# Three dummy matmuls ahead of every expand step instead of the first and last only

## What was changed

It takes away the condition on the batch, so that `keep_busy(3, ...)` is issued in each of the eight `expand` calls and not only in those of batches 0 and 7.

```diff
             def expand(b):
                 w.wait_ge("cT", 2 * b - 2)
-                if b == 0 or b == last:
-                    keep_busy(3, 2 + 2 * (b % 2))
+                keep_busy(3, 2 + 2 * (b % 2))
                 w.wait_ge("tT", b + 1)
                 w.wait_ge(f"in{b}", 32)
```

## What the kernel has to compute

```python
# layer 0: cond, then ffn
t = einsum('bsd,brd->bsr', x, lora_A[ids])            # rank 16
c = einsum('bsr,bdr->bsd', t, lora_B[ids]) + lang_embed[ids][:, None, :]
scale = sigmoid(clip_x) * max(abs(c)) / 127           # one number for all of c
xq = clip(round(c / scale), -128, 127) * scale
gate = einsum('bsh,ih->bsi', xq, wq(w_gate)); up = einsum('bsh,ih->bsi', xq, wq(w_up))
h = fake_quant(silu(gate) * up)                       # again one scale for all of h
x = x + einsum('bsi,hi->bsh', h, wq(w_down))
# layer 1: adapter with layer norm, then 9 experts, top 2 per token
x = x + moe(cond1(x))
```

## Where the time went without the edit

| | before |
|---|---|
| median of three runs | 644.61 us |
| lowest, highest | 642.82, 646.86 us |
| profiled execution: its own time | 642.82 us |
| profiled execution: span | 641.1 us |
| mean granted TensorE clock | 0.973 of full speed |
| TensorE busy | 588.4 us (92%) |
| VectorE busy | 496.8 us (77%) |
| ScalarE busy | 438.4 us (68%) |
| GpSimd busy | 446.2 us (70%) |

### Profiler output for the unedited kernel

How to read it: one execution, slowest core, us unless ns; L and a number is a source line. 1 busy time by engine, 2 the same in 40 slices (tenths; PEclk the granted TensorE clock), 3 DMA queues, 4 the chain that set the end, 5 groups by cost and what they waited for, 6 DMA issues and landing times.

```text
span 641.1 us, 15452 instructions
## 1 busy us (share of the span) xinstructions
PE 588.4 (92%) x4356; PEld 405.2 (63%) x4356; DVE 496.8 (77%) x1309; ACT 438.4 (68%) x744; POOL 446.2 (70%) x596
## 2 busy tenths in 40 slices
PE   7989989998974579999999999999999999999995
PEld 2343337766752356777777777777677777777773
DVE  5789984888987888988988888888776666666653
ACT  3869987988835557778777878777664555555542
POOL 4136640477857986888877888878888777777654
PEclk8989999999996798999999999999999999999998
DMA  8622002274539048999999999976888998988772
GB/s 268 216 68 74 1 1 83 82 227 136 186 116 312 16 120 192 213 172 226 181 178 180 176 164 192 201 120 111 162 171 128 149 140 140 142 140 141 132 102 34
DMA packets 164066, 92.88 MB, mean 145 GB/s; under 512 B 121476, under 2 KB 156948, under 8 KB 163988
## 3 DMA queue, kind: packets, MB, share of 16 engines
q1 hardware_dynamic: 149284, 72.31, 51.0%
q0 software_dynamic: 14080, 19.54, 19.2%
q10 hardware_dynamic: 624, 0.03, 0.1%
HBM read 44.68 MB, written 18.40 MB: 98 GB/s over the span
## 4 chain that ended last, share of the span: by engine, by line
PE 55%; DVE 16%; ACT 9%; issue 7%; POOL 6%; DMA 5%; SPq 1%; POOLq 0%; DVEq 0%; ACTq 0%
PE ps L710 30%; PE ps L761 16%; POOL big L1698 3%; DVE big L1568 2%; DMA small<-in_xT 2%; DMA small<-small 1%; DVE small L1210 1%; PE ps L560 1%; PE ps L565 1%; PE ps L584 1%; DVE big L1407 1%; ACT small L1048 1%; ACT big L912 1%; PE ps L656 1%; PE ps L689 1%
## 5 line engine op out<-in xcount | busy, mean ns | idle before, releaser
L710 PE MATMUL ps<-big,small 128*128 x1608 | 251.9, 313 | 2.6 <-ACT small L993 2.0
L710 PEld LDWEIGHTS ps<-big,small 128*128 128x128 f16 x1608 | 156.9, 98 | 81.3 <-issue 5.0
L1749 POOL DMA_INDIRECT out<-small x67 | 107.4, 1603 | 64.8 <-DVE small L1535 60.8
L761 PE MATMUL ps<-big,small 128*128 x1105 | 131.3, 273 | 0.6 <-DMA small<-small 0.6
L761 PEld LDWEIGHTS ps<-big,small 128*128 128x128 f16 x1105 | 106.4, 98 | 14.7 <-issue 0.7
L999 ACT ACTIVATE small<-small 128x704 f16<-128x704 f32 x67 | 52.6, 786 | 71.7 <-DVE small L1510 71.0
L1526 DVE SCALAR_TENSOR_TENSOR small<-small 128x64 f16<-128x64 f32 (+1 forms) x134 | 72.7, 584 | 28.8 <-ACT small L1003 28.8
L1717 POOL DMA_INDIRECT small<-rows,small x67 | 77.8, 1162 | 11.0 <-issue 10.8
L1003 ACT ACTIVATE small<-small 128x704 f16<-128x704 f32 x67 | 59.1, 882 | 28.2 <-DVE small L1520 28.2
L1510 DVE SCALAR_TENSOR_TENSOR small<-ps,small 128x704 f32<-128x704 f32 x67 | 63.5, 948 | 18.7 <-PE ps L710 17.2
L1725 POOL TENSOR_SCALAR small<-small 128x1 f32<-128x1 f32 x67 | 69.7, 1040 | 0.0
(11 more groups left out here) (261 smaller groups left out, 1029.5 us busy)
## 6 DMA issues: line engine op xcount, KB each, us to landing
big<-in_Wg SPq DMA_DIRECT2D x8, 704.0 KB, 4.6
big<-in_Wu SPq DMA_DIRECT2D x8, 704.0 KB, 8.3
big<-in_Wd SPq DMA_DIRECT2D x8, 640.0 KB, 6.4
rows<-small SPq DMA_DIRECT2D x8, 518.0 KB, 5.0
big<-in_xT SPq DMA_DIRECT2D x8, 512.0 KB, 7.0
small<-in_xT SPq DMA_DIRECT2D x16, 256.0 KB, 4.6
out<-big SPq DMA_DIRECT2D x16, 256.0 KB, 4.2
small<-small SPq DMA_TRANSPOSE x92, 3.7
```

Of the source, the lines that this page charges most:

```text
L710: m = e.matmul(ps[:, 2 * j + h, 0:352], xsT_(t)[:, 2 * xp + k, :], bigh[:, bass.ds(o + (4 * j + 2 * wp + k) * I + 352 * h, 352)], start=(n ...
L761: m = e.matmul(ps[:, 7, 0:H], hTE_(t)[:, hc_, :], bigh[:, bass.ds(o + 8 * I + (6 * wp + c) * H, H)], start=(n == 0), stop=(n == len(terms) ...
L1749: e.indirect_dma_start(out=out[:, :], out_offset=bass.IndirectOffsetOnAxis(ap=IT[:, t:t + 1], axis=0), in_=yw_(t), in_offset=None, compute ...
```

## On the chip

New time over old: 1.0057, so slower.

| | before | after |
|---|---|---|
| median | 644.9 us (9 runs) | 648.24 us (9 runs) |
| lowest, highest | 642.82, 646.86 us | 647.53, 649.86 us |
| ratio, 95% interval | | 1.0057 (1.0041 to 1.0074) |
| profiled execution: its own time | 642.82 us | 646.54 us |
| profiled execution: span | 641.1 us | 644.9 us |

The medians lie 3.3 us apart, the interval allows 2.6 to 4.8 us, and the spans of the two profiled executions differ by 3.8 us.

What follows compares the result with a forecast made beforehand. The prediction took TensorE to pace the serial first 35 us, with 18 added dummy matmuls delaying everything behind. 6 x 0.75 = 4.5 us, taken as 4.3: 644.6 + 4.3 = 648.9 us, range 645.5 to 652.0.

Steps and rivals of the forecast that it cites:

- TensorE's queue sets the pace of the first 35 us: Serial stage before the scale: TensorE has no idle time in the 2.06 us between expands; ScalarE, close behind, does not delay it.
- 6 x 0.75 = 4.5 us: Expands of the six other batches: three dummy matmuls each cost 0.75 us, as ahead of the last expand; 4.5 us in all.
- some tenths are hidden behind TensorE's waits for ScalarE's copies: In the first stage: some tenths may hide where TensorE would have waited for ScalarE's copies, so 4.3 us is taken.
- the delay passes whole into everything behind it: From last expand through maximum and spread to the scale: the delay passes whole, and later stages shift rigidly.
- nothing is gained through the clock: In the first stage: granted clock already 1.00; the fall to 0.58 at 38 to 40 us follows idle time left unfilled.
- The way to the other side, 643 us through stretches of low clock that fall elsewhere,: Later stages: low-clock stretches shift onto idle time instead of matmuls, giving back the 4.3 us and 2 more, for 643 us.

## Afterwards

### Why the prediction was right

The kernel became 3.3 us slower because 18 added dummy matmuls stand ahead of real work in TensorE's queue while TensorE sets the pace: the step from batch to batch grew from 2.06 to 2.81 us, and the first scale came 4.12 us later.

**Forecast: TensorE's queue sets the pace of the first 35 us.** Right. From one batch's expand to the next, 2.06 us before the change became 2.81 us with three dummy matmuls of 512 columns, 3.45 us with six and 2.33 us with three of 128 columns. Nothing absorbed any of it from batch 2 to batch 6. That ScalarE is almost as busy there (2.92 of 3.00 us from 23 to 26 us) did not matter: with the added dummy matmuls ahead of batches 1 to 3 alone, and ahead of 4 to 6 alone, each of the batches that can be compared paid the same 0.75 us.

**Forecast: 6 x 0.75 = 4.5 us, of which some tenths are hidden behind TensorE's waits for ScalarE's copies, so 4.3 us.** The mechanism and the 4.5 us held: the spread of the maxima, which the scale waits for, came 4.12 us later in the profiled execution. The tenths that were taken off had another cause than the forecast gave, and that they were there at all was luck. They lie ahead of batch 1: before the change the profiled execution had a granted clock of 0.66 from 8 to 13 us and reached that expand at 15.94 us by working without a pause; after it the clock was 1.00, TensorE then waited 1.06 us for the input of batch 2, and the expand came at 16.30 us. Of the eight kernels profiled four had the low clock there (0.66 to 0.68) and four had 1.00, with and without added dummy matmuls. In the six that waited for that input it arrived between 14.5 and 15.3 us, so a few tenths of us differ from execution to execution whatever the change. From that expand on the offset grew by 3.76 us, 5 x 0.75.

The price of 0.75 us was read from the three dummy matmuls that already stood ahead of the last batch. For the six other batches it held in full. For the last batch itself it is more than removing them gives back: with no dummy matmul in any expand the distance from the expand of batch 1 to the spread shrank by 0.43 us, and TensorE's wait for VectorE ahead of the spread grew from 0.80 to 1.17 us.

**Forecast: the delay passes whole into everything behind it.** Right within what was measured, and it is what turns a delay of one stage into time of the whole kernel: the last result of that stage, one scale, is what everything else needs. The offset was 4.12 us at the first scale, 4.01 us at the second and 3.78 us at the end; the medians differ by 3.3 us, the interval allows 2.6 to 4.8 us. With twice as many added (36) the kernel was 8.8 us slower (ratio 1.0157, 1.0093 to 1.0222). A theory by which later waits give back a share, and leave 5.5 us at most of that, was tested by this run and fell, if narrowly: it allowed a ratio of 1.0085. But the later stages do not shift as rigidly as the forecast had it. From the second scale to the first matmuls for the expert slots the kernel took 96.44 us before the change and 95.61 us after it, and all six profiled kernels whose first scale came 1.9 us or more later took 0.8 to 1.05 us less there than the kernel before; the one without any dummy matmul in the expands took 0.3 us more. By the first down projection of an expert tile the offset was back at +3.96 us after the change, and with the doubled number it had grown from +7.42 to +8.46 us. Why was not settled.

**Forecast: nothing is gained through the clock.** Right in the stage of the change: the granted clock was 1.00, the level of 2.4 GHz, from 17 to 31 us with no dummy matmul at all in the expand steps. The Trainium skill, "TensorE: Matmul & The Clock Gate", section "What's actually happening", says that the array's clock goes by how busy it has been recently. The trace agrees as far as it goes: the clock held at 1.00 through the matmuls without a pause from 17 to 31 us in all eight executions profiled. What happens behind the stage is less settled. Before the change the clock fell to 0.57 at 36 to 40 us, behind 0.80 us of idle time ahead of the spread. With the 18 put in one row in front of the spread, that idle time was filled and the clock stayed at 1.00 up to 44 us. But with six dummy matmuls ahead of each expand the same 0.80 us stood there unfilled and the clock was 1.00 from 40 to 56 us, so the fall cannot be put down to that idle time alone. Nor did the higher clock show a gain: in the kernel with the row of 18 the second scale came 4.39 us later than before, with 3.14 us of delay put in. The time was not bound by TensorE there but by VectorE, for which TensorE waited 3.11 us instead of 0.93 us. By the whole time a gain of 1 us is not excluded (medians 1.95 us apart; ratio 1.002, 0.9984 to 1.0056).

**The way to the other side, 643 us through stretches of low clock that fall elsewhere,** did not come about. Such a stretch did move (36 to 40 us before, 40 to 44 us after), but the first gate matmul began 4.39 us behind the spread before the change and 4.40 us after it, so nothing came back there.

### What to carry to other kernels

Dummy matmuls that are meant to keep the clock up are free where TensorE would wait anyway. Look first whether the granted clock is below 1.00 there and whether the timeline shows idle time ahead of the place; here it showed neither, and three dummy matmuls cost their full 0.75 us in each batch. Where TensorE sets the pace of a stage that ends in one value that all later work needs, its delay can go to the end of the kernel almost undiminished, as it did here, and the time that the added matmuls occupy is then a good forecast. Read the step from one piece of work to the next: it showed 0.75 us clearly, where whole times of one kernel differed by up to 8.8 us (641.41 to 650.19 us).

### What the runs showed of the hardware

**A VectorE instruction can be held up until GpSimd's is through.** Behind the first scale, in the kernel with six dummy matmuls, a VectorE instruction on 2 elements per partition took 0.69 us in place of 0.17 us and ended at 48.70 us, when GpSimd's product of two SBUF tensors ended at 48.68 us. Three more of the eight kernels profiled show the same, each time with an end within 0.02 us of the product's. A cast of 1024 elements took 0.69 us when it began before such a product, and 1.77 us when one had begun before it. The Trainium skill, "SBUF — State Buffer", section "🔬 SBUF: two separate sides", calls the pair of ports that the two engines share an exclusive lock, held for the whole instruction by the one that starts first; for VectorE it says this of instructions in a mode that uses two ports or with two inputs in SBUF. The times agree with such a lock.

**So gate matmuls that start sooner can make the next step start later.** Before and after the change the first gate matmul began 4.39 and 4.40 us behind the spread of the maxima, and the cast took 0.69 us. In the other six kernels profiled, where the clock fell later, less or not at all, it began 3.2 to 3.8 us behind the spread; there GpSimd's second product began during the instruction ahead of the cast, the cast took 1.75 to 1.79 us, and VectorE reached the gate loop 0.4 to 0.9 us later than the offset at the spread says: offsets of 8.47 against 7.95 us with six dummy matmuls, 3.56 against 3.14 us with the eighteen in one row, but 4.06 against 4.12 us after the change. No run changed this alone.

**Putting bf16 matmuls between f32 ones costs about 0.1 us per place.** Three dummy matmuls of 512 columns cost 0.75 us, three more 0.64 us, and three of 128 columns 0.27 us: about 0.1 us comes once per place, the rest is columns. Put in one row, the 18 took 3.72 us, 0.21 us each, and not the 0.25 us each that they took in threes. Whether the 0.1 us belongs to the change of type, to the change of weights or to something else was not separated.
